# Attention's layer norm applied on ScalarE as a scaled and shifted copy, with v copied from PSUM by ScalarE

### What does this kernel compute?

```python
def _layernorm(x, axis=-1, eps=1e-05):
    m = jnp.mean(x, axis=axis, keepdims=True)
    v = jnp.var(x, axis=axis, keepdims=True)
    return (x - m) / jnp.sqrt(v + eps)

xn = _layernorm(x)
x = x + attn(xn, W_qkv, W_o) + ffn(xn, W1, b1, W2, b2)   # touched
xn = _layernorm(x)
x = x + s4d(xn, ...) + experts(xn, ...)                  # not touched

# attn: 16 heads of 8, causal, with a position bias per head
q, k, v = jnp.split(xn @ W_qkv.T, 3, axis=-1)
weights = softmax(where(causal_mask, min, q @ k.T * scale - slopes * rel))
out = (weights @ v) @ W_o.T
```

### What was edited?

The norm's last step leaves VectorE. GpSimd works out `shift = -(mean * rstd)` with two more instructions of 128x4 after the power, and ScalarE makes `xn = rstd * x + shift`, four activations of 128x128 with a scale and a bias for each partition. The copy of v out of PSUM, one instruction of 128x512, is made by ScalarE in place of VectorE. The places in the list of steps are the same ones.

```diff
+        shift = sb("shift", [P, C])
@@ GpSimd
                 def rstd(self, n):
                     pool.wait_ge(ln_eps, at(n, 1, 1))
-                    nc.gpsimd.tensor_tensor(rstd[:, :], rstd[:, :], minus_half[:, :], ALU.pow).then_inc(ln_rstd, 1)
+                    nc.gpsimd.tensor_tensor(rstd[:, :], rstd[:, :], minus_half[:, :], ALU.pow).then_inc(ln_pow, 1)
+                    pool.wait_ge(ln_pow, at(n, 1, 1))
+                    pool.nop(nofuse=True)
+                    nc.gpsimd.tensor_tensor(shift[:, :], mv[:, :, 0], rstd[:, :], ALU.mult).then_inc(ln_shift, 1)
+                    pool.wait_ge(ln_shift, at(n, 1, 1))
+                    pool.nop(nofuse=True)
+                    nc.gpsimd.tensor_scalar(shift[:, :], shift[:, :], -1.0, None, ALU.mult).then_inc(ln_rstd, 1)
@@ ScalarE, set-up
                     self.keep_k(0, 0, QN)
+
+                    act.wait_ge(k_put, QN)
+                    self.apply_norm(0, 0)
                     self.take_xT(0, 0)
...
                     self.take_transform(0, 4)
+                    act.wait_ge(v_zero, 2)
+                    self.take_v(0, 0)
+                    act.wait_ge(xT_put, 1)
+                    self.apply_norm(1, 1)
+
+                def apply_norm(self, n, par):
+                    act.wait_ge(ln_rstd, at(n, 1, 1))
+                    act.nop(nofuse=True)
+                    for c in range(C):
+                        nc.scalar.activation(xn[:, c, :], x_sb[:, par, c, :], ACT.Identity, bias=shift[:, c:c + 1],
+                                             scale=rstd[:, c:c + 1]).then_inc(ln_done, 1)
+
+                def take_v(self, n, par):
+                    act.wait_ge(v_put, at(n, 1, 1))
+                    nc.scalar.activation(v_aug[:, par, :, :, 0:HD], misc_ps[:, :].rearrange("p (c h d) -> p c h d", c=C, d=HD), ACT.Copy) \
+                        .then_inc(v_taken, 1)
@@ ScalarE, each slot
+                            if kind == "v":
+                                if back:
+                                    act.wait_ge(pv_done, at(n, G, 0))
+                                self.take_v(n + 1, 1 - par)
+                            if kind == "lnx":
+                                act.wait_ge(xT_put, at(n + 1, 1, 1))
+                                self.apply_norm(n + 2, par)
@@ VectorE, set-up
                     dve.wait_ge(k_put, QN)
-                    self.apply_norm(0, 0)
...
-                    dve.wait_ge(v_zero, 2)
-                    self.take_v(0, 0)
                     self.layer_norm(1, 1)
-                    dve.wait_ge(xT_put, 1)
-                    self.apply_norm(1, 1)
@@ VectorE, definitions and each slot
-                def apply_norm(self, n, par):
-                    dve.wait_ge(ln_rstd, at(n, 1, 1))
-                    for c in range(C):
-                        nc.vector.tensor_scalar(xn[:, c, :], x_sb[:, par, c, :], mv[:, c, 0:1], rstd[:, c:c + 1],
-                                                ALU.subtract, ALU.mult).then_inc(ln_done, 1)
...
-                def take_v(self, n, par):
-                    dve.wait_ge(v_put, at(n, 1, 1))
-                    nc.vector.tensor_copy(v_aug[:, par, :, :, 0:HD], misc_ps[:, :].rearrange("p (c h d) -> p c h d", c=C, d=HD)) \
-                        .then_inc(v_taken, 1)
...
-                            if kind == "lnx":
-                                dve.wait_ge(xT_put, at(n + 1, 1, 1))
-                                self.apply_norm(n + 2, par)
...
-                            if kind == "v":
-                                if back:
-                                    dve.wait_ge(pv_done, at(n, G, 0))
-                                self.take_v(n + 1, 1 - par)
```

More of the change, by code:

```diff
@@ L233, in conv_and_attention @@
         ln_rstd = sem("ln_rstd")
+        ln_pow, ln_shift = sem("ln_pow"), sem("ln_shift")
         ln_done = sem("ln_done")
```

### Where does the old version spend its time?

One profiled execution on the slowest core, in us unless ns is written; L12 is line 12 of the kernel. 1 busy time (PEld: TensorE's weight loads), 2 busy tenths in 40 slices (PEclk: granted clock), 3 DMA queues, 4 the chain that ended last, 5 costly groups with the idle time before them and its releaser, 6 DMA issues. The chain is left out here.

```text
span 1714.8 us, 33889 instructions
## 1 busy us (share of the span) xinstructions
PE 1418.5 (83%) x10314; PEld 883.3 (52%) x10314; DVE 1320.4 (77%) x4575; ACT 897.3 (52%) x1773; POOL 817.9 (48%) x1227
## 2 busy tenths in 40 slices
PE   0368888888888888888883987999997987999996
PEld 0355333333333333333331445888895445888885
DVE  6876788888888888887773666888886766888886
ACT  8952555556555655555562645444442544444441
POOL 0011333333333333333321568878873568787873
PEclk9998999999999999999997888999998888999998
DMA  3020111111111111111102200000001000000001
GB/s 117 2 69 7 45 51 51 45 49 44 33 47 50 41 40 50 50 50 45 45 9 64 75 19 13 1 0 0 0 9 35 7 1 1 2 0 0 0 7 44
DMA packets 69575, 52.15 MB, mean 30 GB/s; under 512 B 9329, under 2 KB 67953, under 8 KB 69106
## 3 DMA queue, kind: packets, MB, share of 16 engines
q1 hardware_dynamic: 69490, 51.13, 10.6%
HBM read 17.02 MB, written 8.39 MB: 15 GB/s over the span
## 5 line engine op out<-in xcount | busy, mean ns | idle before, releaser
L941 DVE CUSTOM_DVE_ANT_0 fill_ps<-fill_ps,mask_bf 128x512 f32<-128x512 f32 (+3 forms) x1024 | 474.1, 521 | 68.8 <-PE fill_ps L1146 64.3
L675 ACT ACTIVATE p_sb<-tile_ps 128x1024 f32<-128x1024 f32 x320 | 327.2, 1023 | 223.9 <-PE tile_ps L1176 222.3
L520 POOL TENSOR_SCALAR_AFFINE_SELECT p_sb<-p_sb 128x256 f32<-128x256 f32 (+1 forms) x448 | 190.9, 442 | 454.6 <-ACT p_sb L675 452.7
L1193 PE MATMUL o_ps<-p_sb,v_aug 128*32 128x512 f32 (+3 forms) x2048 | 192.9, 450 | 4.0 <-POOL p_sb L520 3.8
L1844 PE MATMUL z_ps<-fold,dft 128*128 128x128 f32 x1536 | 186.3, 279 | 8.6 <-POOL fold L1458 8.6
L1844 PEld LDWEIGHTS z_ps<-fold,dft 128*128 128x128 f32 x1536 | 180.9, 196 | 9.7 <-POOL fold L1458 9.0
L1805 PE MATMUL z_ps<-ew,xmT 128*128 128x512 f32 x256 | 152.3, 680 | 28.1 <-DVE odd L1662 18.9
L1853 PE MATMUL w_ps<-wout,yg 128*128 (+1 forms) x512 | 155.1, 403 | 20.6 <-DVE h L1712 10.2
L1146 PE MATMUL fill_ps<-ks,qs 62*128 62x512 bf16 (+3 forms) x1024 | 134.7, 301 | 22.2 <-DVE mx L941 19.4
L941 DVE DVE_READ_ACCUMULATOR2_ANT mx<- 128x1 f32 x1024 | 145.1, 142 | 0.0
L1176 PE MATMUL tile_ps<-qs,ks 64*128 64x512 bf16 (+3 forms) x1024 | 126.0, 304 | 21.0 <-ACT p_sb L675 18.2
(11 more groups left out here) (188 smaller groups left out, 2831.4 us busy)
## 6 DMA issues: line engine op xcount, KB each, us to landing
qs<-parts SPq DMA_DIRECT2D x96, 128.0 KB, 2.4
ks<-parts SPq DMA_DIRECT2D x96, 128.0 KB, 2.4
x_sb<-in_x SPq DMA_DIRECT2D x16, 256.0 KB, 2.8
x_scratch<-x SPq DMA_DIRECT2D x16, 256.0 KB, 2.3
qs<-mrow SPq DMA_DIRECT2D x128, 4.0 KB
xin<-x_scratch SPq DMA_DIRECT2D x16, 128.0 KB, 2.2
xin<-x_scratch SPq DMA_DIRECT2D x32, 64.0 KB, 2.1
out<-res SPq DMA_DIRECT2D x16, 128.0 KB, 1.9
```

Of the source, the lines that this page charges most:

```text
L520: last = nc.gpsimd.affine_select(out=blk, in_=blk, compare_op=ALU.is_ge, fill=0.0, base=0, pattern=[[0, 4 if i == 4 else 2], [way, P]], ch ...
L675: nc.scalar.activation(p_sb[:, k % 2, i], tile_ps[:, :, :], ACT.Exp).then_inc(exped, 1)
L941: last = nc.vector.tensor_tensor_reduce(src, src, mask_bf[:, qb % 2, S - width:S], 1.0, LOWEST, ALU.add, ALU.max, mx[:, g % 2, 2 * b + pr, ...
L1193: last = mm(o_ps[32 * j:32 * j + 32, i * P:S], v_aug[:, ppar, i, pk * HG + j, :], p_sb[:, pk % 2, t, b, col:col + S - i * P], start=i == 0 ...
```

### What were the times without the change?

| | |
|---|---|
| time, median of 3 | 1721.21 us (1718.9 to 1723.46) |
| profiled execution, its own time | 1716.59 us |
| its span | 1714.8 us |
| busy, whole span | TensorE 83%, VectorE 77%, ScalarE 52%, GpSimd 48% |
| busy from 285 to 860 us (slots of the first layer) | TensorE 490.1, VectorE 472.7, ScalarE 336.8, GpSimd 200.4 of 575 us |
| granted TensorE clock there | 1.00 |
| norm applied, L911, VectorE | 64 instructions of 128x128, median 343 ns |
| copy of v, L921, VectorE | 16 instructions of 128x512, median 692 ns |
| statistics to power, L491, GpSimd | 16 instructions of 128x4, mean 1040 ns |
| stacking of k (ks<-parts), DMA | 128 KB each, 2.4 us from issue to landing |

### What was predicted before the run?

VectorE was taken to bound the stretch from the copy of v to the next slot; 1721 - 17 (14 slots at 1.2 us) - 1 (set-up) = 1703 us, stated as 1705 us for possible new waits, range 1696 to 1716 us.

### Faster or slower?

Faster: a run takes 1.5% less time than it did.

The changed kernel takes 1695.36 us (median of 4, 1693.92 to 1696.66) where the kernel before takes 1721.36 us in the same measurement: 26.0 us less, a ratio of 0.9849 (95% interval 0.9832 to 0.9866). Its profiled execution took 1696.66 us with a span of 1694.9 us.

What follows compares the result with a forecast made beforehand.

Steps and rivals of the forecast that it cites:

- the cap that the prediction put on the gain of a slot: Start of the next slot: DMAs of k, landing at 663.5, delay its first fill, leaving 1.2 us of 1.8 us.
- allowance for new waits: Whole kernel: some gain may be lost in new waits, so 1705 us was said in place of the summed 1703 us.
- VectorE's 1.8 us: From the copy of v to the next slot: VectorE sheds 0.69 us (v) and 1.11 us (norm) per slot.
- ScalarE's norm: Each slot, before an exponential with 1.17 us of slack: four activations take 1.9 us at most, with no loss counted.
- GpSimd's two steps: Each slot, ahead of masks not waited for at that moment: two further steps of about 0.2 us each.
- The way to a slower kernel: ScalarE's norm and v delay its exponentials; TensorE waits 0.7 us in each of 16 slots, about 1732 us; slower: chance 0.04.
- The set-up: Before the slots: ScalarE, which waited 6.32 us on VectorE's norm, applies it itself; 1 us gained.

### Why was the prediction too cautious?

The direction and the mechanism were right, and the size was not: 16 us less was forecast, to 1705 us in a range of 1696 to 1716 us, and 26.0 us less was measured, 1695.36 us. The step that failed is the cap that the prediction put on the gain of a slot (4.6 us of the miss): it let DMAs hold the next slot back that had in fact landed before. Two microseconds more are its allowance for new waits, and the rest, an estimated 3.5 us, goes with a higher granted clock of TensorE, for which it had no term.

**The main cause.** VectorE's queue sets the pace from the copy of v in a slot's last group to the start of the next slot, and the change takes instructions out of it. When stand-ins of the same size were put back on VectorE in every slot, while ScalarE and GpSimd kept the real work, the kernel took 1718.55 us against 1719.97 us of the kernel before in the same measurement (ratio 0.9997, 0.998 to 1.0015), and TensorE again idled for 1.10 us ahead of the maxima, which it doesn't in the changed kernel. So the gain is VectorE's time, to within that interval. Split in two, the norm alone on ScalarE is worth 1.00 us a slot (1706.75 us in all) and v alone 0.51 us (1710.19 us); the sum, 1.51 us, is within 0.02 us of the 1.53 us that both give together, from 46.86 us a slot to 45.33 us.

**The term that was mis-sized.** The prediction held that not all of VectorE's 1.8 us could be kept, since the DMAs that stack k would hold the next slot's first fill back to 6.2 us after they begin (their 3.81 us of issuing, and then 2.4 us of landing), and took 1.2 us a slot. But 2.4 us counts from the issue of each DMA, and the last of the six is issued 3.2 us after the first, as the timeline of the changed kernel shows (the six together, then the last one from a view that starts later):

```profile
596.22 3.81 SPq L435 DMA_DIRECT2D ks<-parts  x6
599.44 0.60 SPq L435 DMA_DIRECT2D ks<-parts  x1
```

So they have landed about 5.6 us after they began (3.2 + 2.4; the landing events in the traces of both kernels say 5.56 to 5.68 us in every slot). The fill had run 6.48 us after they began (663.78 against 657.30), in the timeline of the kernel before:

```profile
663.78 0.39 PE L1146 MATMUL fill_ps<-ks,qs 62*128 62x512 bf16 x2 [0.46 <-DVE mx L941]
```

In the changed kernel it ran 6.02 us after (647.66 against 641.64), again with VectorE as its last releaser: the cap did not bind, VectorE still did. At three slot starts near the begin and the end of the first layer the profile does name the DMAs, 5.75 to 6.12 us after they began, so they aren't far from being a limit. From the begin of the DMAs to the transpose of the maxima it was 8.96 us (666.26 - 657.30); the forecast had 7.7 us, 1.26 us less, and rounded that down to 1.2, and 7.47 us came of it (649.11 - 641.64). Over the 14 slots that apply a norm, 1.53 us in place of 1.2 us a slot is 4.6 us.

**What a slot does keep.** Four instructions of 128x128 that run for 1.11 us hold the queue for 1.03 us (663.58 to 664.61 in the kernel before), and the copy of v for 0.61 us (657.27 to 657.88), since neighbours overlap. Of these 1.64 us not all is kept. Behind v some 0.2 us are lost again: the sum into x1 starts at 645.37 us, as soon as TensorE's product with Wo is done at 645.24, while VectorE's queue would have had it at about 645.18 (0.52 us after the reduction of 644.66, the spacing of those before it). That leaves 1.44 us; the 0.1 us up to the measured 1.53 us isn't traced to an instruction. The next limit stands right behind: the product with v ends at 649.05 us, as VectorE's maxima do (649.06).

**The allowance for new waits was not needed.** Two microseconds were put on for it. ScalarE's norm took 1.64 us, less than the 1.9 us assumed, and the exponential behind it ends at 649.06 us, before TensorE makes the next tile at 649.32 us. GpSimd's two steps took 0.20 and 0.23 us, as assumed, ahead of masks for which nobody waited. The way to a slower kernel, ScalarE's work falling into the chain of exponentials, did not come: it runs in time for which nothing waits.

**The set-up.** One microsecond was counted. ScalarE's wait for the transposed first sequence did shrink, from 6.32 us to 1.27 us, but the first exponential of slot 0 starts at 168.66 and 167.04 us in two profiles of the changed kernel and at 169.46 and 167.30 us in two of the kernel before: 0.5 us earlier on average, less than two profiles of one kernel differ. Over all eight profiles it starts at 167.04 to 168.66 us where ScalarE applies the first norms and at 167.30 to 169.65 us where VectorE does, 1.1 us apart on average, so the one microsecond fits, but isn't shown. With the set-up put back alone, the first layer ended 1.0 to 2.4 us later.

**The clock's part.** In the profiles, the spans fall from 1714.8 and 1716.1 us to 1694.9 and 1692.4 us, 21.8 us on average. Fourteen slots at 1.53 us are 21.4 us of that; what else moved cancels out, since VectorE's gap of 2.1 us behind the loop's end went, and gaps on ScalarE and in the second layer came. The median times fell by 26 to 27 us. The difference goes with TensorE's clock. It falls to half for 3 to 4 us at a time, in some executions more often than in others, and each fall in the slots costs 1.1 to 1.5 us; of each execution the mean is known. In 13 executions of the kernel before in one measurement the time falls by 1.2 us for each 0.001 of granted clock (1724.01 us at 0.952, 1715.93 us at 0.959), and 0.001 of the mean is 3.4 us at half clock, about one such fall. Twenty executions of the kernel before had 0.952 to 0.959, median 0.955, and its first profile, at 1716.59 us, stands at the upper end; eight of the changed kernel had 0.956 to 0.959, median 0.958. One line fitted through these 28, an estimate, puts the two kernels 22.5 us apart at the same clock.

**What stays open.** Why the changed kernel's executions have the higher clock, which is worth the other 3.5 us, isn't shown: no experiment changed the clock and nothing else.

### What carries over to other kernels?

Before an instruction is moved off a busy engine, look at the stretch where it stands and not at the engine's share: here VectorE was busy for 82% of the loop, and the moved 1.8 us were worth 1.53 us since they stood where TensorE waited for it, while ScalarE, which got 2.2 us of work for them, had idle time at both places. A limit that is to cap a gain, such as DMAs in flight, deserves a count from the last issue itself: here the DMAs had landed 5.6 us after they began and not 6.2, and a third of a microsecond in each slot, 4.6 us in all, was the largest part of the miss. Times of two kernels are best compared at the same granted clock: of the 26 us here, 22.5 us stand at the same clock. Stand-ins on the relieved engine are a direct test of whether its time was the cause.

### What was not expected of the hardware?

- TensorE's clock falls to half in the middle of a loop that otherwise keeps it at 1.00, though the instructions of every round are the same. The kernel before had no such fall in ten slots of one profile and one in the other, the changed kernel none and two, the kernel with v alone moved six, at 1.1 to 1.5 us each. Those six come in a pattern, two slots with a fall and two without, and each 11.5 to 11.8 us after its slot's first exponential. The number varies between executions of one kernel: that kernel's four took 1717.05 us at a mean clock of 0.952 and down to 1706.85 us at 0.960. What decides whether a fall comes isn't settled here.
- Engines stop for 1 to 6 us where the profile shows no wait, at the same instruction in two profiles of one kernel, and elsewhere in another kernel. GpSimd had one such gap of 6.3 us in the second layer of the changed kernel (6.0 us in its second profile). All five profiles in which GpSimd has the norm's two further instructions show it, with 6.0 to 6.3 us, and the three others none over 0.9 us. The waits of GpSimd in the second layer of the changed kernel, then of the kernel before:

```profile
POOL yb L1476 <- issue: 6.3, 1, 6.3
```

```profile
POOL ys L1450 <- issue: 2.1, 5, 0.9
```

  The second layer, which the change doesn't touch, took 768.0 and 765.9 us in the kernel before, 769.6 and 769.5 us in the changed one, 773.0 us with the norm alone moved and 774.1 us with the set-up put back (span less the start of the experts' first matmul). Differences of 5 us between such variants need not be the variant's own.
- The Trainium skill, Runtime: NRT & Kernel Launch, section "Instruction fetch mechanics", says that instructions are fetched ahead in sequence and that a branch out of the pages at hand makes the engine wait for the fetch. That would fit gaps that stand at fixed instructions, move when instructions are added or taken away, and come behind a loop's end. No run here shows the fetches of one engine beside its gap.
